# Node phases of a four-layer graph network: a bf16 matmul of constants ahead of each f32 product and transpose

### What does this kernel compute?

```python
h = relu(layernorm(x)); x = x + mlp_update(segment_sum(mlp_message(h[src], h[dst], edge_attr), dst), h)
h = relu(layernorm(x)); x = x + signed_similarity_propagation(h @ W + b, edge_index, edge_weight, edge_weight_n2)
h = relu(layernorm(x)); h1 = relu(mean_of_neighbours(h) @ W1_l + b1_l + h @ W1_r)
x = x + relu(mean_of_neighbours(h1) @ W2_l + b2_l + h1 @ W2_r)
h = relu(layernorm(x)); x = x + relu(concat(h, softmax_weighted_mean(h[src])) @ lin_w.T + lin_b)
```

### What does the change do?

`ident_b` (128x128) and `iota256` (128x256) are bf16 constants that are written once at the start. A helper multiplies them into 256 columns of PSUM bank 7, which no step reads. It is called once ahead of each f32 product and each f32 transpose of the node phases, so 1800 times in all, and has no semaphore of its own.

```diff
+        def keep_warm(pe):
+
+            pe.matmul(ps[:, 7, 0:SB], ident_b[:], iota256[:], start=True, stop=True)
+
         def products(pe, lhsT, k, w, place):
 
             m = w.shape[1]
             for b, t0, n in parts:
                 for t in range(n):
                     lo = (t0 + t) * P
+                    keep_warm(pe)
                     ins = pe.matmul(ps[:, place + b, t * SPAN:t * SPAN + m], lhsT[0:k, lo:lo + P], w, start=True, stop=True)
             return ins
...
                     for t in range(GT):
+                        keep_warm(pe)
                         ins = pe.transpose(psT[:, t * P:(t + 1) * P], zN[s][:, t, :], ident[:])
                     done(ins, "z_turned")
...
                     for t in range(GT):
+                        keep_warm(pe)
                         ins = pe.transpose(psT[:, t * P:(t + 1) * P], hN[s][:, t, 0:D], ident[:])
                     done(ins, "turned")
```

### What does the profiler show before the change?

One profiled execution on the slowest core, in us unless ns is written; L12 is line 12 of the kernel. 1 busy time (PEld: TensorE's weight loads), 2 busy tenths in 40 slices (PEclk: granted clock), 3 DMA queues, 4 the chain that ended last, 5 costly groups with the idle time before them and its releaser, 6 DMA issues. The chain is left out here.

```text
span 11933.7 us, 253982 instructions
## 1 busy us (share of the span) xinstructions
PE 8064.0 (68%) x86129; PEld 7305.9 (61%) x86129; DVE 7046.0 (59%) x22541; ACT 3152.5 (26%) x6303; POOL 3263.2 (27%) x3207
## 2 busy tenths in 40 slices
PE   5576565655566566666666699899955666666666
PEld 4344544544556566666666599799955555555555
DVE  2796222222223799999999699689943444444444
ACT  1001111111112222222222377567721111111111
POOL 0002556565561000000000100100015555555553
PEclk9866676676665788888888699889956666666666
DMA  4201111111110322222222133123321111111111
GB/s 53 19 13 28 42 42 42 43 41 42 42 43 19 93 66 68 67 68 68 67 68 61 42 98 98 53 83 98 98 29 19 18 18 19 18 19 18 19 19 23
DMA packets 646992, 562.14 MB, mean 47 GB/s; under 512 B 399316, under 2 KB 502836, under 8 KB 646196
## 3 DMA queue, kind: packets, MB, share of 16 engines
q1 hardware_dynamic: 546100, 450.12, 14.4%
q0 software_dynamic: 100352, 104.57, 4.9%
HBM read 526.20 MB, written 28.15 MB: 46 GB/s over the span
## 5 line engine op out<-in xcount | busy, mean ns | idle before, releaser
L748 POOL DMA_INDIRECT msg_G<-msg_src,msg_idx x1568 | 1547.1, 987 | 1710.1 <-ACT msg_idx L825 1226.9
L748 POOL DMA_INDIRECT soft_G<-soft,soft_idx x1568 | 1541.2, 983 | 1382.2 <-ACT soft_idx L825 888.9
L1455 PE MATMUL ps<-att_far,att_ohT 128*128 128x65 bf16 x15582 | 1063.6, 211 | 909.5 <-DVE att_ohT L1402 847.5
L1583 ACT ACTIVATE sage_G<-ps 128x384 bf16<-128x384 f32 (+1 forms) x2650 | 1281.9, 484 | 501.7 <-PE ps L1594 494.8
L1455 PEld LDWEIGHTS ps<-att_far,att_ohT 128*128 128x128 bf16 x15582 | 792.7, 109 | 986.9 <-DVE att_ohT L1402 784.7
L1594 PE MATMUL ps<-T,sage_ohT 128*128 128x192 bf16 x10388 | 1304.8, 247 | 17.3 <-DVE sage_ohT L1551 17.3
L1606 PE MATMUL ps<-sage_G,sage_ohd 128*128 128x192 bf16 x10388 | 1287.0, 245 | 0.0
L1557 DVE TENSOR_SCALAR sage_ohd<-iota,sage_cols 128x256 bf16<-128x256 bf16 x5194 | 1138.7, 279 | 94.2 <-PE ps L1606 64.9
L1455 PE MATMUL ps<-acc,att_ohT 128*128 128x65 bf16 x15582 | 1058.1, 210 | 0.0
L1594 PEld LDWEIGHTS ps<-T,sage_ohT 128*128 128x128 bf16 x10388 | 904.7, 98 | 27.4 <-DVE sage_ohT L1551 17.6
L1606 PEld LDWEIGHTS ps<-sage_G,sage_ohd 128*128 128x128 bf16 x10388 | 899.4, 97 | 0.2
(11 more groups left out here) (438 smaller groups left out, 15245.0 us busy)
## 6 DMA issues: line engine op xcount, KB each, us to landing
sage_rows<-srow SPq DMA_DIRECT2D x424, 320.0 KB, 3.4
acc<-pair_rows SPq DMA_DIRECT2D x196, 448.0 KB, 3.8
att_rows<-pair_rows SPq DMA_DIRECT2D x147, 448.0 KB, 4.0
msg_edge<-edge_attr SPq DMA_DIRECT2D x196, 256.0 KB
sage_rows<-srow SPq DMA_DIRECT2D x106, 288.0 KB, 3.3
msg_G<-msg_src,msg_idx POOLq DMA_INDIRECT x1568
soft_G<-soft,soft_idx POOLq DMA_INDIRECT x1568
att_rows<-pair_rows SPq DMA_DIRECT2D x49, 256.0 KB, 3.4
```

The costliest lines, as they stand in the source:

```text
L748: eng.indirect_dma_start(B["G"][h][:, j, :], None, src_table, bass.IndirectOffsetOnAxis(ap=B["idx"][h][:, j:j + 1], axis=0)).then_inc(gath ...
L1455: ins = pe.matmul(ps[:, bank + s % 2, c * W65:(c + 1) * W65], ohT[s % 2][:, f, half, c * P:(c + 1) * P], rows_of[:, half, k, :], start=(ha ...
L1583: act.activation(G[s % RING][:, 0:m, :], ps[:, s % RING, 0:m * 3 * D].rearrange("p (c n) -> p c n", c=m), ACT.Copy).then_inc(S["taken"], 1)
```

### How long did it take before?

| | |
|---|---|
| median of 3 runs | 11940.3 us (11921.8 to 11973.5) |
| the profiled execution's own time | 11935.7 us |
| its span in the profile | 11933.7 us |
| mean granted TensorE clock | 0.764 |
| TensorE matmuls | 8064.0 us busy (68%), 86129 instructions |
| TensorE weight loads | 7305.9 us busy (61%) |
| VectorE | 7046.0 us busy (59%) |
| ScalarE | 3152.5 us busy (26%) |
| GpSimd | 3263.2 us busy (27%) |

### What was predicted before the run?

TensorE, mostly last to end in the six node phases and at 1.2 GHz, was taken as the bound. Gains of 32, 22 and 35 us, plus 10 and minus 10, were summed to about 85 us less: 11858 us, range 11790 to 12010.

### What happened to the run time?

Run time went up by 0.96%.

The changed kernel took 12063.5 us (median of 10 runs, 12031.4 to 12117.4) beside 11953.8 us for the kernel before on the same chip: ratio 1.0096, 95% interval 1.0076 to 1.0117. It is slower by about 110 us, where a gain of 82 us was forecast (11858 against the 11940.3 of the first three runs).

The account below looks back on a forecast made before the run.

Parts of the forecast that it names:

- A companion costs its own columns, whatever stands beside it: Node phases: a 256-column bf16 matmul adds about 111 ns at 2.4 GHz, making a product with its companion 330 ns.
- 22 us of gain in the phase after the first SAGE pass: Phase after the first SAGE pass: products at 330 ns, 108 ns less each at full clock, save 22 us.
- Which operands have 64 rows: First phase: the f32 transpose, called 64-row, takes 421 ns against 273 ns in the SAGE pass, so clock 1.00 is disbelieved.
- The clock rises: Node phases: bf16 companions beside f32 work were expected to raise TensorE's clock from about 0.50, 1.2 GHz.
- The rival in the forecast: Node phases: clock stays 1.2 GHz, companions average 150 ns, 270 us, a third absorbed: about 12120 us; slower by over 0.5%: 0.20.
- The size of the gain at full clock: Node phases: at full clock a product with companion takes 330 ns, 108 less; a transpose with companion 228 ns, unchanged.
- The forecast pair: Node phases, full clock: product 219 ns plus companion 111 ns, 330 ns together.
- warming up: Node phases: warming up takes back perhaps 10 us, as much as hidden weight loads add.
- 32 us were forecast: First phase: 300 products, each 108 ns shorter at full clock, save 32 us.
- 35 us in the other phases, whose work has gaps: Other node phases: 700 products, but gaps of some 3 us where the clock may fall again; 35 us counted.
- The sum: Whole kernel: all gains and the loss together make about 85 us less.
- 10 us added: Node phases: weight loads hiding behind the wide companion add perhaps 10 us of gain.

### Why was the prediction wrong?

The bf16 matmul that the change puts ahead of each f32 product and transpose is called its companion here, and the number of rows that a matmul sums over its height. The forecast was 11858 us, 0.7% less than before; the kernel came out 0.96% slower (12063.5 us beside 11953.8), and 1.08% slower in a second comparison. **Main cause:** 200 of the 1200 f32 products, those with the weights `w_l` in the two phases after the SAGE passes, have operands of 64 rows, and the companion put ahead of each has 128. Changing height there and back at every product holds TensorE up: the pair takes 0.945 us at 1.2 GHz, while a 65-row product with the same companion takes 0.533 us, and before the change products of either height took 0.446 us each. With the companions beside those 200 products cut to 64 rows and nothing else altered, the kernel took 11860.5 us against 11862.2 us for the kernel before (ratio 0.9996, interval 0.9984 to 1.0007). The Trainium skill's page "TensorEngine Tiling (Array Packing)", section "Key Properties", says that changing the tiling mode drains TensorE. If a matmul of 64 rows counts as another mode than one of 65 or 128, these traces agree, with 0.41 us per pair at 1.2 GHz as the price of going to the other height and back.

Point by point:

- *A companion costs its own columns, whatever stands beside it* (330 ns for a product with its companion at full clock, applied to all 1200 products). This is the step that failed. The forecast counted 22 us of gain in the phase after the first SAGE pass, whose ten groups hold 100 of the 64-row products; it grew from 124.9 to 178.8 us. With 64-row companions there it took 99.5 us: the forecast gain of 22 us was there to be had (25.4 us), and 79 us were lost to the mismatch. Not all of the 79 us is the hold-up itself: it is 0.41 us a pair at 1.2 GHz and 0.30 us at 2.4 GHz, so 30 to 41 us for 100 pairs. The rest goes with the clock, which is 0.62 in that phase with 128-row companions and 0.89 with 64-row ones. In the phase after the second SAGE pass the mismatch cost 42 us (236.6 against 195.0), about what its 100 pairs alone account for.
- *Which operands have 64 rows.* The forecast calls the f32 transpose a 64-row one. Its form, 128*64, is 128 rows and 64 weight columns, so it has the companion's height; the `w_l` products are the 64-row ones, and the forecast does not set them apart.
- *The clock rises.* It did: 0.51 to 0.78 in the phase after the message pass, and 0.74 in the first phase from 89 us on. Where heights change it rose less (0.62, 0.55); in the last phase it stayed at 0.52. The Trainium skill, "TensorE: Matmul & The Clock Gate", section "What's actually happening", has the low clock as the default and activity as what releases it. The rise with the companions agrees, but the profile's busy time does not show what differed: in the first phase TensorE was busy 151.0 us before and 150.7 us after. The rival in the forecast, a clock that stays at 1.2 GHz and some 150 ns for each companion, at about 12120 us, named the right side for the wrong reason.
- *The size of the gain at full clock.* The forecast pair was 330 ns; it measured 280 ns, and the trace shows the f32 weight load starting together with the companion ahead of its product. But at 1.2 GHz the pair is 533 ns against about 440 for the product alone, and a transpose with companion 430 ns against 234. Apart from about 10 us for warming up, the forecast had the first phase at the high clock throughout. There 32 us were forecast and none came (168.1 us against 168.4; the same phase code took 163.2 us in one other trace): the clock's gain and the companions' cost came out about even.
- *35 us in the other phases, whose work has gaps.* Little of it came. The last phase lost 10 us, which is its 100 products at some 0.09 us each at the low clock. The phase after the message pass gained 1 to 5 us. The phase after the attention pass took 112 us in one execution and 135 us in another against 114, by where the clock rose.
- *The sum.* Its terms, 32, 22 and 35 us, with 10 us added and 10 us taken back, make 89 us, where the forecast says about 85 and names a time 82 us lower; this decides nothing. With the 64-row products left without companions, the remaining 1600 were worth a ratio of 0.9990 (0.9979 to 1.0000), at most 0.2%, and not the 0.7% forecast. So even without the mismatch the prediction would have been too hopeful: with 64-row companions beside the 64-row products the change saves 25 us after the first SAGE pass, and loses 13 us after the second (195.0 against 181.8) and 10 us in the last phase. After the second SAGE pass TensorE waits up to 7.7 us ahead of each group's transposes, and these start at 1.2 GHz, 0.43 us each with a companion and 0.23 us without; the clock rises only behind them. There TensorE was busy 118.6 us with 64-row companions against 112.6 before, and its waits for VectorE's layernorm result grew from 42.8 to 49.9 us, which together is the 13 us; why the waits grew is open.

Companions beside the 64-row products alone cost 91 us (ratio 1.0077, interval 1.0058 to 1.0096), 0.77 of the 0.96 to 1.08%, and the other 1600 alone saved about 0.1%; together they cost 0.3 to 0.4% more than these two add up to. One reading is that the mismatched pairs also keep the clock low for the other work around them, whose companions then cost more than they bring. That reading, and the share of the 79 us put down to the clock above, is argued from the clock rows, not isolated by a run.

### What carries over to other kernels?

Before placing one TensorE instruction beside another, compare the number of rows that they sum over. Here 64 rows next to 65 or 128 cost 0.4 us more per pair at 1.2 GHz, nearly as much as the product itself, while 65 next to 128 took the same 0.533 us as 64 next to 64. So a filler matmul beside 64-row work had to have 64 rows too, or the work had to be padded by one row (ratio 1.0014 instead of 1.0096). And a filler pays only where the clock then stays up for most of the time: at the low clock each cost 0.09 us beside a product and 0.2 us beside a transpose, while at the high clock a product with its filler took 0.28 us, against 0.44 us for the product alone at the low clock.

### What did the runs show of the hardware?

- The hold-up, the extra time where matmuls of 64 rows and of more than 64 take turns, is symmetric: 0.945 us for a 64-row product behind a 128-row companion and 0.94 us for a 65-row product behind a 64-row companion. It shrinks by only a quarter at twice the clock: where the clock had risen the mismatched pair took 0.576 us, against 0.28 us matched, still 0.30 us more:

```profile
7763.44 0.28 PE L278 MATMUL ps<-iota,ident_b 128*128 128x256 bf16 x1
7763.65 0.43 PE L287 MATMUL ps<-w_l,after_sage_accS 64*128 64x64 f32 x2
7764.01 0.28 PE L278 MATMUL ps<-iota,ident_b 128*128 128x256 bf16 x1
```

- The number of weight columns did not matter in this way: transposes with 64 weight columns ran between companions with 128 at 0.43 us a pair, 0.21 us from the companion's start to the transpose's and 0.22 us on to the next.
- A busy TensorE alone did not raise the clock: it stayed at 0.50 through the phase after the first SAGE pass of the kernel before, busy 110.8 of 126 us.
- The granted clock of the first phase before, 1.00, was not what its instructions ran at: its 64-column transposes took 421 ns, about as in the later phases at 0.50 (418 ns), and 273 ns in the SAGE pass at 1.00. No clock is recorded in that trace ahead of 409 us. The same holds for the first phase with 64-row companions beside 65-row products, shown at 1.00 with pairs of 0.94 us. A duration of a known form tells the level better than the clock ahead of a trace's first recorded change.
